# Gated cross-attention and a tree-routed feed-forward attention on one core: last batch's scores from raw rows, single-pass turns, copy-out three pairs behind, gathers in pace

## The edit

It has six parts.

1. A Newton step is three instructions: `ve` is half of the variance, and the last two are joined; `LN_STEPS` is 14.
2. The statistics of batches 2 and 3 stand ahead of `evac_q(1)`, and six `hold` matmuls go.
3. Batch 3's x2t turns raw X and needs no normalised rows; its node scores are of raw rows, and DVE corrects them: score times the row's scale, plus the sum of the node's weights times minus mean times scale, plus the bias (`score_shift`, new `evac_scores`). The sum comes from two more matmuls with ones in batch 2's node scores. `normed` of batch 3 stands behind the routing.
4. T in the trees is `nc.tensor.transpose` instead of a matmul against the identity, and in tree 0 it comes one pair sooner (two at i = 0).
5. DVE copies y three pairs behind (`Y_LAG`), not two; the PSUM banks for y stay two.
6. Of tree 1's gathers the last eight, and of tree 2's the last twelve, wait for `s_full`, two for each tile of the last attention.

```diff
-LN_STEPS = 17
+LN_STEPS = 14
...
-            return n if s == 0 else PAIRS * (s - 1) + LOADS + 5 + n
+            return max(0, n - 1) if s == 0 else PAIRS * (s - 1) + LOADS + 5 + n
...
+            link(nc.gpsimd.memset(ones32[:, :], 1.0))
...
-            for s in range(SETS):
...
-                    if s < SETS - 1:
-                        pool.wait_ge(y_full, min(PAIRS * (s + 1) + 4 + t, NP - 1))
...
+            for s in range(2):
+                stored(s)
+                for t in range(T if s == 0 else 2 * TB):
+                    pool.wait_ge(y_full, PAIRS * (s + 1) + 4 + t)
+                    gather_y(s, t)
+            stored(2)
+            for t in range(TB):
+                gather_y(2, t)
+            later = [(s, TB * b + t) for b in range(1, B) for s in (2, 1) for t in range(TB * (2 - s), TB * (3 - s))
+                     if TB * b + t < T]
+            for m, (s, t) in enumerate(later):
+                pool.wait_ge(s_full, 1 + m // 2)
+                gather_y(s, t)
...
             def second_norm_pe(b):
-                pe.wait_ge(xn_ready, XN2_TURN(b))
+                if b == B - 1:
+                    pe.wait_ge(a_free, turn["o", b, 0] + 1)
+                    pe.wait_ge(d_free, turn["o", b, 1] + 1)
+                else:
+                    pe.wait_ge(xn_ready, XN2_TURN(b))
+                rows_of = X if b == B - 1 else XS
...
+                if b == B - 2:
+                    for k in range(KT):
+                        last = nc.tensor.matmul(ps[:, w * TB:w * (TB + 1)], ones32[:, :], NODET[:, k, :],
                                                 start=(k == 0), stop=(k == KT - 1))
...
-            hold(6)
...
+            hold(4)
+            second_norm_pe(B - 1)
+            hold(3)
+            node_scores_pe(B - 1)
...
             rank(0)
-            hold(18)
-            second_norm_pe(B - 1)
-            hold(2)
-            node_scores_pe(B - 1)
...
-                            last = nc.tensor.matmul(ps_exp[:, u % 2, D * (1 - k) + P * a:D * (1 - k) + P * (a + 1)],
-                                                    GX[:, u % GXR, k, a:D:2], ident[:, :], start=True, stop=True,
-                                                    skip_group_check=True)
+                            last = nc.tensor.transpose(ps_exp[:, u % 2, D * (1 - k) + P * a:D * (1 - k) + P * (a + 1)],
+                                                       GX[:, u % GXR, k, a:D:2], ident[:, :])
...
-                elif (step - 5) % 4 == 2:
-                    link(nc.vector.tensor_scalar(nt[:, 0, lo:hi], nt[:, 1, lo:hi], -0.5, 1.5, ALU.mult, ALU.add))
                 else:
-                    link(nc.vector.tensor_tensor(y0[:, lo:hi], y0[:, lo:hi], nt[:, 0, lo:hi], ALU.mult))
+                    link(nc.vector.scalar_tensor_tensor(out=y0[:, lo:hi], in0=nt[:, 1, lo:hi], scalar=-1.5,
+                                                        in1=y0[:, lo:hi], op0=ALU.add, op1=ALU.mult))
...
+                    if b == B - 1:
+                        last = nc.vector.scalar_tensor_tensor(
+                            out=SC[:, n, :], in0=ps_d[:, w * t:w * (t + 1)], scalar=y0[:, n:n + 1], in1=SC[:, n, :],
+                            op0=ALU.mult, op1=ALU.add)
...
+            def score_shift(b):
...
+                for t in range(TB):
+                    last = nc.vector.scalar_tensor_tensor(out=SC[:, lo + t, :], in0=node_sum[:, :], scalar=shift[:, t:t + 1],
+                                                          in1=nbb[:, :], op0=ALU.mult, op1=ALU.add)
...
+            for b in range(2, B):
+                dve.wait_ge(x_in[b], 16)
+            for step in range(2):
+                row_stats(2 * TB, T, step)
             evac_q(1)
...
-            for b in range(2, B):
-                dve.wait_ge(x_in[b], 16)
...
-            for step in range(1, LN_STEPS + TB):
+            for step in range(1, X2T_STEP):
                 second_norm(B - 1, step)
             evac(("x2t", B - 1, 1), copy(XT[:, 1, :], ps_d[:, :]))
+            for step in range(X2T_STEP, LN_STEPS):
+                second_norm(B - 1, step)
+            score_shift(B - 1)
             evac_scores(B - 1)
             for step in range(ROUTE_STEPS + TB):
                 route(T - TB, T, step)
+            for step in range(LN_STEPS, LN_STEPS + TB):
+                second_norm(B - 1, step)
...
-            for i in range(NP + 2):
+            for i in range(NP + Y_LAG):
...
-                r = i - 2
+                r = i - Y_LAG
```

More of the change, by code:

```diff
@@ L35 @@
 FIRST_Y = [42, 46]
+Y_LAG = 3
 EPS = 1e-5
@@ L114, in build @@
         onesb = sb("onesb", [P, P], BF16)
+        ones32 = sb("ones32", [P, P])
+        node_sum = sb("node_sum", [P, SETS * NODES])
+        shift = sb("shift", [P, TB])
         iota_row = sb("iota_row", [P, P])
@@ L330, in turned_at @@
             s, n = divmod(u, LOADS)
-            return n if s == 0 else PAIRS * (s - 1) + LOADS + 5 + n
-        turns = {turned_at(u): u for u in range(SETS * LOADS)}
+            return max(0, n - 1) if s == 0 else PAIRS * (s - 1) + LOADS + 5 + n
+        turns = {}
+        for u in range(SETS * LOADS):
+            turns.setdefault(turned_at(u), []).append(u)
         loads = {}
@@ L686, in _ @@
             for i in range(NP + 1):
-                if i in turns:
-                    u = turns[i]
+                for u in turns.get(i, []):
                     s, n = divmod(u, LOADS)
@@ L877, in second_norm_pe @@
             def second_norm_pe(b):
-                pe.wait_ge(xn_ready, XN2_TURN(b))
+                if b == B - 1:
[4 more added lines that the diff above has]
+                rows_of = X if b == B - 1 else XS
                 for k in range(KT):
-                    transposes(("x2t", b, k), [XS[:, TB * b + t, P * k:P * (k + 1)] for t in range(TB)])
+                    transposes(("x2t", b, k), [rows_of[:, TB * b + t, P * k:P * (k + 1)] for t in range(TB)])
             def node_scores_pe(b):
@@ L1107, in row_stats @@
                 elif step == 2:
[L1108 removed]
+                    link(nc.vector.tensor_scalar(ve[:, lo:hi], mv[:, lo:hi, 1], EPS, 0.5, ALU.add, ALU.mult))
                 elif step == 3:
@@ L1366, in _ @@
                     if b == 0:
-                        for step in range(2 * k, min(2 * k + 2, LN_STEPS)):
+                        for step in range(2 * k + 2, min(2 * k + 4, LN_STEPS)):
                             row_stats(2 * TB, T, step)
```

34 lines of the change are left out of this document (21 added, 13 removed).

## What the kernel has to compute

```python
x = x + tanh(g_xattn) * cross_attention(q=layernorm(x), kv=ctx)      # 16 heads, causal, Wq Wk Wv Wo
h = layernorm(x)                                                      # (x - mean) / sqrt(var + 1e-5)
def fff(h):                                                           # once for each of q, k, v
    cur = 0
    for _ in range(4):
        score = h . node_w[cur] + node_b[cur]
        cur = 2 * cur + 1 + (score >= 0)
    leaf = cur - 15
    return relu(h @ w1[leaf] + b1[leaf]) @ w2[leaf] + b2[leaf]        # 256 -> 64 -> 256
x = x + tanh(g_ffn) * softmax(q @ k.T / 16) @ v                       # per batch, 512 x 512
```

## The kernel as it stood

| what | value |
|---|---|
| median of 3 timed runs | 574.88 us (573.96 to 576.07) |
| the profiled execution's own time | 570.38 us |
| span of the profiled execution | 568.2 us |
| PE busy | 457.1 us, 80% of the span |
| DVE busy | 343.6 us, 60% |
| ACT busy | 203.2 us, 36% |
| POOL busy | 139.6 us, 25% |
| mean granted PE clock | 0.922 |

### One profiled run, no edit

One profiled execution on the slowest core, in us unless ns is written; L12 is line 12 of the kernel. 1 busy time (PEld: TensorE's weight loads), 2 busy tenths in 40 slices (PEclk: granted clock), 3 DMA queues, 4 the chain that ended last, 5 costly groups with the idle time before them and its releaser, 6 DMA issues.

```text
span 568.2 us, 9557 instructions
## 1 busy us (share of the span) xinstructions
PE 457.1 (80%) x2901; PEld 277.9 (49%) x2901; DVE 343.6 (60%) x1093; ACT 203.2 (36%) x420; POOL 139.6 (25%) x165
## 2 busy tenths in 40 slices
PE   3878769899896998899788720498988989858998
PEld 2443325345543355454435410276866866435776
DVE  4738678786678855888494673035556567305442
ACT  2210235454444533456356000034443434204332
POOL 8402400500025000000000017552554344760000
PEclk9876979999998879999999965599999999979999
DMA  8652590129103090005200985556757856530101
GB/s 257 162 188 82 166 179 1 68 84 202 23 2 113 2 210 14 1 2 157 68 2 20 188 163 186 186 157 198 252 204 234 248 167 197 149 102 28 39 28 57
DMA packets 60745, 68.00 MB, mean 120 GB/s; under 512 B 6040, under 2 KB 56021, under 8 KB 60693
## 3 DMA queue, kind: packets, MB, share of 16 engines
q1 hardware_dynamic: 54615, 54.24, 35.3%
q0 software_dynamic: 5152, 12.95, 7.4%
q10 hardware_dynamic: 928, 0.20, 0.2%
HBM read 40.20 MB, written 26.87 MB: 118 GB/s over the span
## 4 chain that ended last, share of the span: by engine, by line
PE 58%; DVE 18%; issue 9%; SPq 6%; DMA 4%; DVEq 2%; ACT 1%; another core or an unknown queue 1%; ACTq 1%
PE ps_max L1061 5%; PE ps_exp L822 5%; PE ps_max L800 4%; PE ps_pv L839 4%; PE ps_max L1032 4%; SPq L425 4%; DVE ps_max L1202 4%; PE ps_a L1045 3%; PE ps_exp L1014 3%; PE ps_d L1045 3%; PE ps_a L760 3%; DMA QK<-MT 3%; PE ps_a L1083 3%; PE ps_d L1083 2%; PE ps_d L760 2%
## 5 line engine op out<-in xcount | busy, mean ns | idle before, releaser
L650 ACT ACTIVATE PT<-ps_exp 128x512 f32<-128x512 f32 (+1 forms) x176 | 94.3, 558 | 134.1 <-PE ps_exp L827 132.9
L1202 DVE CUSTOM_DVE_ANT_0 ps_max<-ps_max,maskw 128x384 f32<-128x384 f32 (+1 forms) x128 | 79.7, 635 | 37.1 <-PE ps_max L800 35.1
L538 POOL DMA_INDIRECT xs_dram<-XS,POSI x48 | 46.7, 973 | 194.7 <-DVE POSI L1436 155.7
L800 PE MATMUL ps_max<-QK 96*128 96x128 bf16 (+3 forms) x256 | 68.5, 321 | 17.7 <-DVE MX L1202 11.8
L822 PE MATMUL ps_exp<-QK 99*128 99x512 bf16 (+3 forms) x256 | 66.4, 314 | 3.6 <-DMA QK<-MT 3.6
L706 ACT ACTIVATE PT<-ps_max,B1T 64x128 f32<-64x128 f32 x93 | 33.7, 363 | 49.2 <-PE ps_max L1032 23.6
L1014 PE MATMUL ps_exp<-ident,Q 128*128 128x128 f32 x192 | 27.4, 287 | 28.3 <-DMA Q<-xs_dram 28.3
L839 PE MATMUL ps_pv<-PT,VA 128*32 128x128 f32 (+3 forms) x512 | 49.8, 465 | 0.0
L822 PEld LDWEIGHTS ps_exp<-QK 99*128 99x128 bf16 x256 | 24.3, 101 | 42.6 <-issue 16.8
L827 PE MATMUL ps_exp<-maskt,identb 128*128 128x128 bf16 (+2 forms) x176 | 44.4, 252 | 0.0
L1205 DVE TENSOR_REDUCE MX<-ps_max 128x2 f32<-128x512 f32 (+1 forms) x48 | 32.5, 687 | 18.5 <-PE ps_max L804 18.0
(11 more groups left out here) (194 smaller groups left out, 805.9 us busy)
## 6 DMA issues: line engine op xcount, KB each, us to landing
ys_dram<-PARTS SPq DMA_DIRECT2D x45, 256.0 KB
QK<-parts_dram SPq DMA_DIRECT2D x36, 256.0 KB, 7.5
parts_dram<-PARTS SPq DMA_DIRECT2D x16, 384.0 KB, 2.6
Q<-xs_dram SPq DMA_DIRECT2D x24, 256.0 KB
QK<-parts_dram SPq DMA_DIRECT2D x24, 128.0 KB, 2.6
X<-in_x_dram SPq DMA_DIRECT2D x4, 512.0 KB, 8.0
out_dram<-X SPq DMA_DIRECT2D x16, 128.0 KB, 1.7
XS<-in_ctx_dram SPq DMA_DIRECT2D x3, 512.0 KB, 6.0
```

What stands on the lines that cost most here:

```text
L538: nc.gpsimd.indirect_dma_start(out=xs_dram[s][:, :], out_offset=bass.IndirectOffsetOnAxis(ap=POSI[:, c:c + 1], axis=0), in_=XS[:, t, :], i ...
L650: nc.scalar.activation(PT[:, grp % 2, heads[0]:heads[-1] + 1, START[j]:START[j] + w], ps_exp[:, k % EXP_BANKS, 0:w * len(heads)].rearrange ...
L800: last = nc.tensor.matmul(ps[:, a, :], q_of(b, HG * hg + h, ROWS, P * i, P * (i + 1)), k_of(b, HG * hg + h, ROWS, 0, w), start=(a == 0), s ...
L1202: nc.vector.tensor_tensor_reduce(scores, scores, maskw[:, S - w:S], 1.0, LOWEST, ALU.add, ALU.max, MX[:, b % 2, hg, i, heads[0]:heads[0] + ...
```

## Timing with the edit

The kernel now needs 3.1% less time.

The changed kernel takes 554.49 us (median of 10 runs, 550.95 to 556.45), the kernel before 571.14 (10 runs, 567.87 to 576.07) on the same chip: a ratio of 0.9692 with a 95% interval of 0.9655 to 0.9730. It is faster by 16.7 us in the medians. Here and in the table of experiments a median is over all runs, a ratio over those that were not in a slower state of the chip. The prediction was 550.7, in a range of 541 to 562: the time lies inside, the gain was forecast half as large again (24.2).

What follows compares the result with a forecast made beforehand. TensorE was taken to bound the kernel, with 58% of the chain of waits. Terms -3.9 (start-up), -0.3, -4.0 (tail), -10 (trees), -6 (gathers) sum to -24.2 from 570.38: 546.2 profiled, plus 4.50 gives 550.7; range 541 to 562.

Steps and rivals of the forecast that it cites:

- The base: Sum made against the profiled 570.38 us, then 4.50 added to reach the median of three timed runs, 574.88.
- Newton steps: Normalisation chains: three fewer small DVE instructions each, -0.6 in batch 0 and -0.3 for the attention's woven chains.
- Statistics moved: Start-up: 3.34 of statistics fit into DVE's idle 5.70, removing PE's 3.06 wait at batch 0's first maxima; -3.3.
- what becomes late next is the transfer of the maxima, which starts sooner by the same: Start-up, batch 0: the maxima's transfer is next to be late, and starts earlier by the 3.3 gained.
- The tail: Behind the last projection: scores need only raw X, DVE sets the end; -4.0 (-3 to -4.5), carried to the scatters.
- Turning rows in the trees: Trees: T by transpose takes 0.44, not 1.03; -7.5 for trees 1 and 2, -2 for tree 0.
- DVE then decides: Pairs with T: PE's share falls to 1.99, DVE's copies repeat after 1.94, so a pair takes 2.1, not 2.58.
- y three behind: Trees: copying y one pair later frees DVE from waiting for it; -0.5 (0 to -2.6).
- DVE's 1.94: Trees: the repeat time of DVE's five copies per pair, taken as the bound of pairs without T, then about 2.05.
- Gathers: Last attention: pacing leaves some ten gathers back to back instead of 21; -6 (0 to -11.7).
- the stall: Last attention: DVE's 12.92 wait, released when POOL's back-to-back gathers ended; 11.7 lost, half expected to go.
- The slower rival: Trees: transposes might not hold up PE's clock; +28 over 24 pairs, 584 or 588.7 us; chance 0.04.

Runs made afterwards that it cites:

- stats_old: Changed kernel with the statistics of batches 2 and 3 back in batch 0's first unit: 555.88 us, 0.9740 of the kernel before.
- mt_first: Changed kernel, the second half of batch 1's loads starting only when the second group's maxima are loaded: 548.12 us, 0.9600 of the kernel before.
- turns_old: Changed kernel with T by a matmul against the identity again: 559.43 us, 0.9797 of the kernel before.
- lag2: Changed kernel with y copied two pairs behind instead of three: 554.54 us, 0.9673 of the kernel before.
- scatters_even: Changed kernel with POOL's scatters of trees 1 and 2 one for each pair of slots: 555.72 us, 0.9724 of the kernel before.
- loads_split: Changed kernel with PE's two register loads per pair split, one behind h and one behind y: 555.18 us, 0.9745 of the kernel before.
- gathers_old: Changed kernel with the gathers issued as in the kernel before: 560.12 us, 0.9801 of the kernel before.
- gathers_even: Changed kernel with twelve of tree 1's gathers in the trees and sixteen later ones paced one per 1.6 tiles: 546.47 us, 0.9591 of the kernel before.
- even_no_wait: gathers_even's order of gathers without the waits for the sixteen later ones: 560.65 us, 0.9830 of the kernel before.

## Looking back

### Why the prediction was right or wrong

**The base.** The 4.50 that were added from the profiled time to the median were an accident of three runs: over ten, the median of before is 571.14, 0.76 above the profiled 570.38. Without it the forecast would have been 547, and the miss is 7.5 us, not 3.8: that it looks as small as it does is luck. The time would still have been in the range (537 to 558). The range's upper end does not follow from the bounds: with each of them at its weak end (-0.6 and -2, +1, -3, -4, 0) the sum is -8.6, 561.8 or 566.3, not 562.

**Newton steps: right, as far as it can be seen.** 0.66 sooner at the normalised rows and 0.38 at PE's transposes, and PE's wait there is gone. The -0.3 for the attention's woven chains can't be seen in a stage that moved by +3.8 and -1.9.

**Statistics moved: the cover was right, what comes next was wrong.** The 5.70 of DVE did cover them, and PE's 3.06 are gone. The step that failed is "what becomes late next is the transfer of the maxima, which starts sooner by the same": it does start 5.4 sooner, but its end is that of the twelve loads of batch 1, before the change as after it, and so it takes 2.5 longer. In stats_old the scores behind it come no later (90.0); in mt_first, where the second six wait for it, the mark is reached 6 to 7 sooner; how much of that is the move's own gain no run separates. So -3.3 was some -1 to -3 in the time of the kernel, by stats_old, with 0 not ruled out, and the profile of before had the sign of it: in that stretch the load took 4.76.

**The tail: right.** -4.0 forecast, -3.9 and -3.7 measured, and 3.3 to 3.5 by undoing it (with the shorter Newton chain left in). DVE set the end, and the normalised rows behind the routing took away its wait for the ranks, as forecast.

**Turning rows in the trees: the shorter T came as forecast, what decides a pair behind it did not, and the term was sized far too large.** T fell to 0.56 (0.44 forecast), a pair that meets nothing late takes 2.12, and 2.1 was forecast. But the averages of pairs with T fell only from 2.60 and 2.58 to between 2.20 and 2.44: some 4.3 us for the sixteen, where 7.5 was forecast. In the others something comes late to PE that the long T had covered: a relu (2.82 at 375.99), DVE's rows, "issue". The earlier trace rows showed PE without a gap, and I took the whole of what lay under it to be met in time; the price of an uncovered pair was to be read from the pairs without T, which had gaps already. The step that failed is "DVE then decides", with 2.1 for every pair. -7.5 and -2 were some -4.6 in all, by turns_old, and of these 1.9 lie ahead of the first h, where I had put nothing. The whole stretch from the first T to the last attention fell by 3.4 and 4.6, where 10 was forecast. T one pair sooner was not tried apart.

**y three behind: right that it is worth next to nothing.** DVE's wait for y went, and no pair is shorter for it: without T they take 2.11 and 2.04 (trees 1 and 2) before, 2.41 and 2.10 after, 2.19 and 2.10 in the second profile. DVE's 1.94 is not what they run at. What they do run at was not settled: not the lag (lag2), not the scatters two in a row (scatters_even); the register loads ahead of h seem to have a part (loads_split). That the pairs without T became longer takes back some of what T gained, and its cause is open.

**Gathers: right in size, by a count that was off, so partly by luck.** Half of the stall went, 5.6 and 4.0 in the profiles and 5.3 by gathers_old, against -6. The run was fourteen and sixteen gathers, not ten, because PE's first tiles were done in time to let more go; that the rest of the stall stays for the length of the run is shown by gathers_even and even_no_wait.

**The slower rival.** It didn't happen: in the windows shown, 395 to 434 and 450 to 477 us, the granted clock is 1.00, with transposes in the place of the matmuls. The sentence of the Trainium skill that I had set beside it (page "TensorE: Matmul & The Clock Gate", section "Part 4: PE-mode transpose") isn't put to the test by this: h and y stand between the transposes, and no run here has transposes alone for long.

### What to carry to other kernels

A step that a shorter one takes the place of may have been the cover for what comes late beside it: price the shortened stage by its own uncovered stretches, not by the engine's work. A small load that many wait for should not be issued into a bulk load that nobody needs yet; the wait belongs on the bulk. Runs of POOL's indirect transfers beside work that hangs on PE's signals are worth pacing evenly, and the length of the run is what to look at: in the last attention of this kernel the first six of a run cost nothing.

### What was not expected of the hardware

PE's signals come late while POOL issues indirect gathers back to back: at runs of fourteen to twenty, DVE took up what PE had finished 8.5 us later (500.53 against 492.0) or waited 11.04 until the run had ended, though the maximum of a tile needs nothing of those gathers. With eight in a row 3.7 are left, with ones and twos none. The lateness sets in behind the sixth gather or so, and not at one place of PE's work: in gathers_old (run from 476.90) DVE's maximum at 483.19 waits 0.83 and its copy of turned rows at 486.84 is the first late one (2.77), in the changed kernel (run from 481.25) the first is the o product of 488.30. In the trees of scatters_even five in a row were enough (4.55). Why it is so no run here shows. And a load of 12 KB took from 1.72 to 7.38 us by what else was in flight.
